# One addition and one product of a state-space tower's preparation, each moved one state later

**Profiler page.** How to read it: one execution, slowest core, us unless ns; L and a number is a source line. 1 busy time by engine, 2 the same in 40 slices (tenths; PEclk the granted TensorE clock), 3 DMA queues, 4 the chain that set the end, 5 groups by cost and what they waited for, 6 DMA issues and landing times. The chain is left out here.

```text
span 1649.6 us, 16239 instructions
## 1 busy us (share of the span) xinstructions
PE 1254.3 (76%) x4360; PEld 599.0 (36%) x4387; DVE 1364.8 (83%) x1541; ACT 944.9 (57%) x1523; POOL 1219.4 (74%) x709
## 2 busy tenths in 40 slices
PE   3577787768788687786646689888987988898564
PEld 1232333324243332333225534353434434343323
DVE  2388888888898888889968689969997997899766
ACT  3566675765758566674624555564556555555474
POOL 5579788796987969789948369747883976697331
PEclk9699999898998989999986799999999989998877
DMA  4311010120102011020024100000000000000001
GB/s 66 108 52 51 1 77 26 54 68 0 78 33 78 26 52 52 0 78 26 0 93 164 33 1 0 1 1 0 0 0 0 0 0 0 1 0 0 9 1 38
DMA packets 26307, 52.40 MB, mean 32 GB/s; under 512 B 14392, under 2 KB 20288, under 8 KB 21376
## 3 DMA queue, kind: packets, MB, share of 16 engines
q1 hardware_dynamic: 25472, 50.12, 8.8%
q0 software_dynamic: 768, 1.57, 0.6%
HBM read 49.85 MB, written 1.84 MB: 31 GB/s over the span
## 5 line engine op out<-in xcount | busy, mean ns | idle before, releaser
L618 ACT ACTIVATE ps<-delta,A_tok 128x512 f32<-128x512 f32 x384 | 257.4, 685 | 139.0 <-DVE decay L929 87.9
L414 POOL TENSOR_TENSOR dbu<-xdt,arena 128x1536 f32<-128x1536 f32 x86 | 303.7, 3532 | 0.1
L482 POOL TENSOR_TENSOR dbu<-xdt,delta 128x512 f32<-128x512 f32 x192 | 243.8, 1284 | 41.7 <-ACT delta L779 38.5
L1354 PE MATMUL ps<-arena,ident 128*128 128x512 f32 x512 | 266.6, 646 | 10.0 <-DVE arena L934 10.0
L771 ACT ACTIVATE ps<-delta,A_mix 128x512 f32<-128x512 f32 x192 | 131.9, 687 | 196.9 <-DVE hs L1137 175.9
L1137 DVE TENSOR_TENSOR_SCAN hs<-ps,dbu 128x512 f32<-128x512 f32 x192 | 220.9, 1206 | 16.2 <-issue 16.2
L1477 PE MATMUL ps<-xdt,arena 128*128 128x512 f16 (+1 forms) x412 | 162.2, 394 | 55.1 <-DVE h L1126 25.2
L489 POOL TENSOR_TENSOR zs<-zs,decay 128x1024 f32<-128x1024 f32 x64 | 150.7, 2354 | 24.7 <-DVE decay L1142 14.9
L929 DVE TENSOR_TENSOR_SCAN hs<-ps,dbu 128x512 f32<-128x512 f32 x129 | 148.6, 1203 | 19.1 <-ACT ps L618 12.0
L1478 PE MATMUL ps<-xdt,arena 128*128 128x512 f16 (+1 forms) x412 | 161.6, 392 | 0.0
L1479 PE MATMUL ps<-xdt,arena 128*128 128x512 f16 (+1 forms) x412 | 161.4, 392 | 0.0
(11 more groups left out here) (239 smaller groups left out, 2422.0 us busy)
## 6 DMA issues: line engine op xcount, KB each, us to landing
arena<-b_scratch SPq DMA_DIRECT2D x32, 1024.0 KB, 4.7
xdt<-in_L_attn_W_in SPq DMA_DIRECT2D x3, 1536.0 KB, 7.0
decay<-in_L_attn_W_in SPq DMA_DIRECT2D x3, 1536.0 KB, 6.4
out<-h SPq DMA_DIRECT2D x4, 384.0 KB, 2.6
arena<-in_L_tok_in_proj_w SPq DMA_DIRECT2D x2, 576.0 KB, 6.1
zs<-in_L_ffn_w_in SPq DMA_DIRECT2D x1, 768.0 KB, 9.3
arena<-in_L_tok_out_proj_w SPq DMA_DIRECT2D x2, 288.0 KB, 4.2
decay<-in_L_attn_W_in SPq DMA_DIRECT2D x1, 576.0 KB, 4.2
```

Of the source, the lines that this page charges most:

```text
L414: g.tensor_tensor(dbu_slot(i), xdt_t, row.to_broadcast([P, NC, T]), ALU.mult).then_inc(s("dbu_done"), 1)
L482: g.tensor_tensor(dbu[:, n % 2, c, :], xdt_m[:, c, :], b_m[:, c, :], ALU.mult).then_inc(s("m_dbu_done"), 1)
L618: A(bank(decay_bank(n, c)), delta2[:, it % 2, c, :], ACT.Exp, scale=A_tok[:, it // SEQS, c, n:n + 1]).then_inc(s("decay_ready"), 1)
L1354: last = mm(bank(c), ident[:, :], prod[:, n % 2, c, :], start=False, stop=n == NS - 1)
```

**Starting point.**

- time, median of 3 runs: 1652.44 us (1652.36 to 1653.33)
- the profiled execution's own time, its span: 1651.36 us, 1649.6 us
- VectorE (DVE) busy: 1364.8 us, 83%
- GpSimd (POOL) busy: 1219.4 us, 74%
- TensorE (PE) busy: 1254.3 us, 76%
- ScalarE (ACT) busy: 944.9 us, 57%
- `dbu` product of a state on GpSimd, L414: 128 of them, mean 3.5 us
- one state on VectorE in that stretch, three scans and the head product: 4.48 us (starts at 350.66 and 355.14 us)

**Task.**

```python
delta = softplus(dt @ dt_proj_w + dt_proj_b)
deltaA = exp(delta[..., None] * A)
dBu = delta[..., None] * Bm[:, :, None, :] * u[..., None]
h = scan(deltaA, dBu)                    # h[l] = deltaA[l] * h[l-1] + dBu[l]
y = einsum('bldn,bln->bld', h, Cm) + u * D
x = x + y * silu(res) @ out_proj_w
```

**Modification.**

`softplus_total` of the next sequence moves on VectorE from behind state 12 to behind state 13. `xdt_product` moves on GpSimd from state 13, behind the `dbu` product for state 15, to the front of state 14, behind the tail of state 13. Nothing is added or taken away.

```diff
             for it in range(ITS):
                 for n in range(NS):
+                    if n == 14 and it + 1 < ITS:
+                        xdt_product(it + 1)
                     if n + 2 < NS:
                         dbu_product(it, n + 2)
                     elif it + 1 < ITS:
                         dbu_product(it + 1, n + 2 - NS)
                     if n == 12 and it + 1 < ITS:
                         softplus_rest(it + 1)
-                    if n == 13 and it + 1 < ITS:
-                        xdt_product(it + 1)
                     tail_product(it, n)
...
                 if n == 11:
                     softplus_lost(nx)
-                if n == 12:
+                if n == 13:
                     softplus_total(nx)
```

**Forecast.** The prediction took the gate to wait for GpSimd's last tail, so VectorE's -3.5 us, GpSimd's 0 +- 0.3 us and 0 at the gate gave 0 +- 2 us over seven preparations: 1652.0 us, between 1648.0 and 1655.0 us.

**Outcome.** The edit cost 0.95% of the run time.

The changed kernel took 1667.23 us (median; 1665.76 to 1674.14), and the kernel before, run beside it, 1652.56 us. The ratio is 1.0095, with a 95% interval of 1.0073 to 1.0117: about 15 us slower. (The ratios in this document are those on record, with their intervals; they differ by up to 0.11% from the quotient of the two medians.)

A forecast was written before the change was run, and what follows sets the result against it.

The forecast's parts named there:

- VectorE gets its 3.48 us wait in front of softplus's last addition back: On VectorE, the addition arrives at about 348.9 us, after GpSimd's subtraction ends (347.90 us); up to 3.5 us back per preparation.
- GpSimd's chain from the subtraction to the last tail keeps its length, within 0.3 us: On GpSimd, same products in another order, idle well under half a microsecond: 0 +- 0.3 us per sequence.
- The stretched product: GpSimd product overlapping VectorE's addition, 4.94 against 3.42 us for the same shape; its 1.5 us were expected to stay.
- The gate comes at the same time, because it waits for GpSimd's last tail: At the gate, 0 change: TensorE's last sum waits for GpSimd's tail of state 15; VectorE will wait elsewhere, before the gate.
- the sum over a sequence is zero: Per sequence: -3.5 us on VectorE, 0 +- 0.3 us on GpSimd, 0 at the gate; seven preparations 0 +- 2 us.
- The slower way that was named: Addition waits out state 15's product; GpSimd pays a second stretched instruction, 7 x 1.5 us; about 1663 us; slower: 0.13.

**Why the prediction was wrong.**

The prediction was no change, 1652.0 us in a range of 1648.0 to 1655.0 us; measured were 1667.23 us, 0.95% slower (0.73% to 1.17%).

**The main cause.** The change moves TensorE's idle time from a place where it costs nothing to the place right in front of the gate, and the output projection behind the gate, in four of seven sequences the last sum before it too, then runs at half the granted clock. In the sequence read closely (its gate at 374.47 us in the kernel after, 369.64 us in the kernel before) TensorE waited 1.89 and 3.06 us for GpSimd's last two tails, and the first half of the projection took 4.21 us at a granted clock of 0.50, before 2.22 us at 1.00. With the changed order kept and those gaps filled by TensorE products that nothing uses, the projection took 2.22 us again and the kernel 1653.31 us, against 1653.36 us for the kernel before it ran beside (ratio 0.9995, 0.9986 to 1.0005).

Point by point:

- *VectorE gets its 3.48 us wait in front of softplus's last addition back.* Right: in all seven preparations inside the loop the wait was gone.
- *GpSimd's chain from the subtraction to the last tail keeps its length, within 0.3 us.* Right: from the start of the subtraction to the end of the tail of state 15 it took 23.84 to 23.88 us in the seven sequences, before 23.88 to 23.91 us. The stretched product came too, 4.95 us against 4.94 us before, while the addition took 1.90 us instead of 2.80 us; it came just before the product instead of just behind the start of a tail. The Trainium skill, in "SBUF — State Buffer", section "Who interferes with whom", says that a VectorE instruction with two inputs in SBUF contends with a GpSimd instruction that reads SBUF; the trace agrees, with 4.95 us for a product that takes 3.43 us beside the scans.
- *The gate comes at the same time, because it waits for GpSimd's last tail.* Right for three of the seven gates, 25.14 to 25.15 us after the start of the subtraction (before, 25.16 to 25.18 us in all seven). The other four came after 26.07 to 26.09 us: the tail was on time, but TensorE's last sum between tail and gate took 2.08 instead of 1.12 us.
- *So the sum over a sequence is zero.* This step failed. It took the gate as the end and added up only VectorE and GpSimd. TensorE's work at the gate, the last sum in front of it and the projection behind it, was taken at its old duration, though the change altered what TensorE does in front of it. VectorE used to stand still behind state 12, TensorE stood idle with it there (7.79 us), fell to the low clock (a mean granted clock of 0.66 from 350 to 360 us in the kernel before) and was back at the full one before the gate (1.00 from 360 us on), all while GpSimd set the pace. With VectorE running on, TensorE finished its sums early and had nothing to do just when the gate was next.
- *The loss lies on the path.* Behind the gate TensorE works through its list: first half of the projection, the transposes for the sequence after, the skip term. Their time grew by 1.99, 0.46 and 0.16 us in the sequence read closely. ScalarE's copy of the transposed tokens waited 3.30 us for TensorE instead of 0.89 us, and its copy of C for state 2, which waits for a product that TensorE makes later still, began 11.60 us behind the gate instead of 9.08 us. Both stand in ScalarE's order in front of decays of state 2, and VectorE waited 1.51 and 2.27 us in that state, before 1.35 us once. About half of that was made good again: from the gate to the next subtraction it was 75.04 us, before 73.79 us. From the first gate to the last it was 858.48 - 173.13 = 685.35 us, before 843.61 - 171.97 = 671.64 us: 13.7 us more over seven distances, 1.30 to 2.30 us each. Of the 13.7 us, 3.6 us are the four late gates; the other 10.1 us lie behind a gate. The first gate is 1.16 us later, but the subtraction ahead of it, in front of everything that the change moves, began at 147.98 instead of 146.80 us already. What follows the last gate took 0.9 us longer, which was not followed up.
- *The slower way that was named*, a second stretched product on GpSimd (about 1663 us), did not happen: there was one per preparation, as before. The time fell on that side, by another way.

After the two traces the loss looked like a matter of VectorE's lead alone. That was wrong too: with the addition alone behind state 13 the kernel took 1654.48 us, since the late tail of state 13 held VectorE back 2.89 us inside state 15 and TensorE had sums to do until the gate (0.45 us idle, projection 2.22 us). With the delta-u product alone moved it took 1655.41 us. The cost needs both: the addition's move lets VectorE run ahead, and the product's move lets it keep its lead until it waits 2.90 us for GpSimd's `dbu` product of the next state 0.

The Trainium skill bears on this in "TensorE: Matmul & The Clock Gate", section "HAM oscillation — how this bites in real kernels": a wait between groups of products that is long enough makes the next group start at the low clock. The trace agrees, with 4.21 us against 2.22 us for the same twelve products. There the wait is for a DMA, here it is for another engine's product.

**What to carry to other kernels.**

When a wait is taken from an engine that isn't the slowest, follow where the idle time of every other engine goes, TensorE's above all: about 4 us of TensorE's idle time in a sequence that cost nothing behind state 12 cost 2 us a sequence in front of the gate. That GpSimd, which the gate waits for, stays as busy and as fast as before does not exclude a loss; the loss here came from the first TensorE work behind the new gap, which ran at half the clock with the path going through it. Filling a gap with unused products gave the clock back only where there was a gap: the same eighteen products cost 20 us in the kernel that had hardly any (0.74 us in front of the last sum). Read more than one sequence: the one read closely here shows no delay up to the gate, and four of seven have one.

**What the hardware showed that was not expected.**

The loss was not the same in every sequence: in one and the same run of the changed kernel the first half of the projection took 4.21 us behind some gates, 3.69 or 3.70 us behind others, and 2.22 us behind the last one. The gates with 3.69 or 3.70 us are among the four in front of which the last sum already ran at the low clock (2.08 us). The idle time in front of the last two sums hardly told the two kinds apart: 1.90 to 1.91 us and 3.02 to 3.04 us at the second, fourth and sixth gate, 1.89 to 1.90 us and 3.06 us at the first, third and fifth, where the last sum took 1.12 to 1.13 us and the projection 4.21 us.

The granted clock in front of the gate does not tell that behind it. With the addition alone moved, its mean in the 9 us before the gate was 0.68, and the projection ran at 1.00; in the changed kernel it was 1.00 in those 9 us, and the projection ran at 0.50. In the first case TensorE had been busy with its sums until 0.45 us before the last one, in the second it had stood idle for 1.89 and 3.06 us in front of the last two.
